# A recommendation tower on one core: a third gram slot, a repack half on GpSimd, and the first layer in single blocks

## The chip, the cores and the metric

The kernel runs on one core of one Trainium2 chip. The metric is the device time of one launch in microseconds (us), and lower is better. The engines are TensorE (PE, its weight loads PEld), VectorE (DVE), ScalarE (ACT), GpSimd (POOL) and SyncE (SP). Each runs its own list of instructions in order, and semaphores alone hold one back for another.

## The reference, cut to what matters

Each of 512 rows looks up 39 embeddings of 64 numbers, takes the dot products of all pairs (741), adds 16 dense values and runs three dense layers.

```
e = stack([tbl_f[ids[:, f]] for f in range(39)], axis=1)      # 512 x 39 x 64
gram = einsum('bfd,bgd->bfg', e, e)
z = gram[:, row, col]                                         # pairs above the diagonal: 741
h = concatenate([z, dense_ctx], axis=1)                       # 512 x 757
h = maximum(h @ W_top1 + b_top1, 0)                           # 512
h = maximum(h @ W_top2 + b_top2, 0)                           # 256
y = h @ W_top3                                                # 512 x 1
```

The tables hold 1000 to 125,000 rows.

## The kernel before

The batch is cut into four tiles of 128 rows. The order of the work is one list written out by hand, `STEPS`, which TensorE, VectorE and ScalarE each walk through, doing their own part of every step; SyncE and GpSimd have lists of their own. A step is one of these:

- `hot` s: the look-up of one of the 21 smallest tables, for all 512 rows, as a product with one-hot words. SyncE loads the table (L290) and its ids (L281). ScalarE turns the ids into offsets within a chunk, two halves per table (`place_ids`, L400, write at L408); VectorE compares these with 0, 1, 2, ... (`prepare_hot`, L360; the blocks at L370, 4 or 5 of them) and splits the f32 table into three bf16 parts (second part L364, third part L374); TensorE multiplies (`look_up`, L466, L479). Four tables make a set, which ScalarE copies to `embT` (L389). Sixteen products on zeros (L569) precede the first look-up.
- `turn` (t, k): the other 18 tables are gathered by GpSimd, row by row, with one indirect DMA per table and tile (L332), 72 in all, in groups of 8, 8 and 2 per tile. TensorE transposes a group (L498) into one of two `turn_ps` banks, and ScalarE, with VectorE for turns behind the last look-up, copies it to `embT` (L338, L346, L389).
- `gram` t: the pair products of a tile, in 6 batches of 5 or 6 pairs, each for two halves (L502, L516). A batch goes to one of two PSUM slots (`gram_bank`, L216, two banks each), ScalarE takes one half out and VectorE the other (`take_grams`, L349, writes at L389 and L356).
- When a tile's gram is out, `repack` (L253, DMA at L258) moves it to `zT` in the layout of the first layer, 12 DMAs a tile, 6 for each half s. SyncE issues all of tiles 0 to 2; for tile 3 SyncE issues four, ScalarE two and GpSimd six.
- `l1` (t, half): two of the four output blocks of the first layer for a tile, 7 products a block, each two instructions in the trace (L521, L535), into the two `wide_ps` banks by turns, taken out by ScalarE (L411, L417).
- `l2` and `l3` v: second (L540, L549) and third (L553, L557) layer, for tiles 0 to 2 together (v = 0) and for tile 3 (v = 1). The result is stored by SyncE (L317).
- `fill`: four products on zeros into `wide_ps[0]` (L564).

Behind the look-ups the order before is: gram 0, turn (2,0), gram 1, turn (2,1), fill, turn (2,2), gram 2, turn (3,0), first layer of tiles 0 and 1 and half of 2, turn (3,1), the other half of 2, turn (3,2), gram 3, second and third layer of tiles 0 to 2, first layer of tile 3, second and third layer of tile 3.

GpSimd's list is the 72 gathers in the order of the tiles and then its repack. SyncE's is the table and id loads (each waits for its buffer), the layers' weights, the repacks, the store.

## Time and profile before

| | us |
|---|---|
| median of 3 runs | 143.37 |
| lowest and highest | 142.12, 143.58 |
| the profiled execution | 142.25 |
| span of its profile | 140.43 |

The view in order of time has for each engine a line per run of equal instructions: start, length, engine, source line, operation, result and operands, count, and in brackets how long the engine had been idle and what released it. SPq and ACTq are the issue of DMAs. A DMA's landing is not its issue: the list of DMA issues gives the median time between the two.

### The profile page before, as it was taken

The numbers are of one execution on the slowest core, as the hardware profiler recorded it, in microseconds if no ns is written. First come the engines' busy times: TensorE is split into PE (matmuls) and PEld (weight loads), VectorE is DVE, ScalarE is ACT, GpSimd is POOL, SyncE is SP. The second block draws the span as 40 slices with busy tenths as digits, with TensorE's granted clock in tenths as the row PEclk, the third lists the DMA queues.
The fourth block names the chain that finished last, engine by engine and source line by source line (L and its number), as shares of the span: only waits on it lengthen the run. The fifth ranks groups of instructions, "written<-read, shape, count | busy, mean of one in ns | idle before, by whom it ended". The sixth has DMA issues, their size and how long they took to land.

```text
span 140.4 us, 4526 instructions
## 1 busy us (share of the span) xinstructions
PE 130.7 (93%) x1948; PEld 116.6 (83%) x1948; DVE 80.2 (57%) x172; ACT 70.1 (50%) x132; POOL 80.6 (57%) x84
## 2 busy tenths in 40 slices
PE   5979999999999999999998997999796897999994
PEld 2359999998999999999988995999795896953992
DVE  1299999999999999999104777470000024600000
ACT  4369385777878193683044777472222144622222
POOL 1677778778788788877877787777820000071000
DMA  4898886767867756479671132233321000031000
GB/s 135 241 317 248 222 247 193 233 187 204 277 204 216 206 169 176 133 218 327 149 173 34 33 85 62 68 92 79 81 58 54 0 0 5 0 89 43 0 0 1
DMA packets 11889, 18.46 MB, mean 131 GB/s; under 512 B 3922, under 2 KB 5609, under 8 KB 11869
## 3 DMA queue, kind: packets, MB, share of 16 engines
q1 hardware_dynamic: 9057, 15.22, 35.8%
q0 software_dynamic: 2496, 2.59, 9.5%
q10 hardware_dynamic: 316, 0.36, 0.8%
q8 instruction: 15, 0.25, 0.7%
q14 instruction: 5, 0.04, 0.1%
HBM read 16.37 MB, written 0.00 MB: 117 GB/s over the span
## 4 chain that ended last, share of the span: by engine, by line
PE 77%; SPq 11%; DMA 4%; ACT 3%; issue 1%; DVE 1%; ACTq 0%
PE gram_ps L479 44%; PE gram_ps L516 13%; SPq L258 11%; PE wide_ps L535 9%; PE gram_ps L549 5%; PE turn_ps L498 3%; DMA shared<-ids_hot 3%; PE turn_ps L557 1%; DMA zT<-hot_words 1%; ACT embT L389 1%; DVE hot_words L370 1%; ACT chunk_of L408 1%; PE wide_ps L564 1%; ACT hot_words L389 0%; ACTq L432 0%
## 5 line engine op out<-in xcount | busy, mean ns | idle before, releaser
L332 POOL DMA_INDIRECT emb<-tbl,idx x72 | 77.1, 1071 | 24.9 <-issue 21.6
L479 PE MATMUL gram_ps<-hot_words,shared 125*64 125x256 bf16 x1116 | 62.5, 273 | 1.0 <-DVE hot_words L370 1.0
L479 PEld LDWEIGHTS gram_ps<-hot_words,shared 125*64 125x64 bf16 x1116 | 60.0, 110 | 3.1 <-DVE hot_words L370 1.5
L370 DVE TENSOR_SCALAR hot_words<-chunk_of 125x1024 bf16<-125x1024 f16 x93 | 34.9, 437 | 1.9 <-ACT chunk_of L408 1.9
L408 ACT ACTIVATE chunk_of<-shared,first_row 125x512 f16<-125x512 int32 x42 | 27.5, 712 | 7.9 <-DMA shared<-ids_hot 7.7
L535 PE MATMUL wide_ps<-zT,w_sb 128*128 128x128 f32 x224 | 26.1, 276 | 2.5 <-DMA zT<-hot_words 1.8
L535 PEld LDWEIGHTS wide_ps<-zT,w_sb 128*128 128x128 f32 x224 | 25.4, 192 | 3.6 <-DMA zT<-hot_words 2.0
L516 PE MATMUL gram_ps<-embT 64*78 64x78 f32 x512 | 21.3, 233 | 2.7 <-ACT embT L389 2.4
L516 PEld LDWEIGHTS gram_ps<-embT 64*78 64x78 f32 x512 | 19.9, 146 | 4.6 <-issue 2.4
L389 ACT ACTIVATE embT<-turn_ps 64x256 f32<-64x256 f32 (+1 forms) x36 | 13.5, 375 | 9.1 <-PE turn_ps L498 8.4
L364 DVE TENSOR_TENSOR shared<-shared 125x512 f32<-125x512 f32 (+1 forms) x21 | 15.5, 736 | 2.8 <-DMA shared<-tbl 2.8
L417 ACT ACTIVATE h<-wide_ps,b_sb 128x128 f32<-128x128 f32 x16 | 5.9, 368 | 21.3 <-PE wide_ps L535 19.1
L346 DVE COPY embT<-turn_ps 64x256 f32<-64x256 f32 (+1 forms) x12 | 4.5, 379 | 20.9 <-PE turn_ps L498 20.6
L374 DVE TENSOR_TENSOR shared<-shared 125x512 f32<-125x512 f32 (+1 forms) x21 | 15.4, 733 | 0.0
L258 POOL DMA_DIRECT2D zT<-last_gram x6 | 3.1, 527 | 20.7 <-DVE last_gram L356 20.7
L356 DVE COPY shared<-gram_ps 78x390 f32<-78x390 f32 (+1 forms) x12 | 7.0, 587 | 10.9 <-PE gram_ps L516 10.0
L389 ACT ACTIVATE embT<-gram_ps 128x1024 f32<-128x1024 f32 (+1 forms) x6 | 6.6, 1104 | 11.8 <-PE gram_ps L479 11.8
L389 ACT ACTIVATE shared<-gram_ps 78x390 f32<-78x390 f32 (+1 forms) x12 | 6.6, 546 | 4.4 <-PE gram_ps L516 3.9
L549 PE MATMUL gram_ps<-h,w_sb 128*128 128x384 f32 (+1 forms) x32 | 7.4, 384 | 0.0
L569 PE MATMUL gram_ps<-h 128*128 128x512 bf16 x16 | 6.0, 560 | 1.5 <-DVE h L377 1.5
L549 PEld LDWEIGHTS gram_ps<-h,w_sb 128*128 128x128 f32 x32 | 4.9, 191 | 2.0
L498 PE MATMUL turn_ps<-ident,emb 128*128 128x128 f32 x36 | 6.4, 287 | 0.0
(20 smaller groups left out, 29.0 us busy)
## 6 DMA issues: line engine op xcount, KB each, us to landing
shared<-ids_hot SPq DMA_DIRECT2D x9, 512.0 KB, 5.0
shared<-tbl SPq DMA_DIRECT2D x12, 224.0 KB
shared<-tbl SPq DMA_DIRECT2D x9, 280.0 KB
w_sb<-w SPq DMA_DIRECT2D x7, 256.0 KB
emb<-tbl,idx POOLq DMA_INDIRECT x72, 3.9
shared<-ids_hot SPq DMA_DIRECT2D x2, 256.0 KB
w_sb<-w SPq DMA_DIRECT2D x1, 512.0 KB
shared<-tbl SPq DMA_DIRECT2D x12, 26.0 KB
```

The costliest lines, as they stand in the source:

```text
L258: eng.dma_start(zT[at:at + rows, t, s, 0:n, :].rearrange("r c j -> r (c j)"), src.rearrange("r c j -> r (c j)")).then_inc(done, 16)
L332: pool.indirect_dma_start(out=emb[:, DIM * row:DIM * (row + 1)], out_offset=None, in_=tables[ORDER[GROUP_AT[k] + i]], in_offset=bass.Indir ...
L364: nc.vector.tensor_tensor(parts[:, i, 1, 0:kc, :], parts[:, i, 0, 0:kc, :], upper[:, i, 0, 0:kc, :, 1], ALU.subtract).then_inc(second_made, 1)
L370: ins = nc.vector.tensor_scalar(hot[:, s % AHEAD, k:kc:kc // 2, :], chunk_of[:, s % AHEAD, :, :], float(k), None, ALU.is_equal)
L374: nc.vector.tensor_tensor(parts[:, i, 2, 0:kc, :], parts[:, i, 1, 0:kc, :], upper[:, i, 1, 0:kc, :, 1], ALU.subtract).then_inc(parts_made, 1)
L389: return nc.scalar.activation(dst, src, ACT.Copy)
L408: nc.scalar.activation(chunk_of[:, s % AHEAD, half, :], ids_all[0:TP, n % LOT_RING, s - LOTS[n][0], :], ACT.Identity, bias=first_row[:, ki ...
L479: ins = nc.tensor.matmul(gram_ps[g % 2][DIM * h:DIM * h + DIM, at:at + 256].rearrange("d (t b) -> d t b", t=TILES), upper[:, i, a, k, :, 1 ...
L498: ins = nc.tensor.transpose(turn_ps[n % TURN_RING][0:width, TILE * j:TILE * (j + 1)], emb[:, at:at + width], ident[:, :])
L516: ins = nc.tensor.matmul(gram_bank(q, h)[0:GW, GW * c:GW * (c + 1)], pair, pair, start=True, stop=True)
L535: ins = nc.tensor.matmul(l1_ps(m).rearrange("p (s j) -> p s j", s=2), w1_sb[:, c, 128 * m:128 * (m + 1)], zT[:, t, :, c, :], start=(c == 0 ...
L549: ins = nc.tensor.matmul(l2_ps(v, m), w2_sb[:, k, 128 * m:128 * (m + 1)], h1[:, k, columns(v)], start=(k == 0), stop=(k == M1 - 1))
```

## The change

- `gram_bank` counts batches over all tiles, in a ring of three: the third slot is the pair of `wide_ps` banks. The waits follow: a batch waits for the eviction of the third before it; the gram of tile 3 waits, ahead of its third batch, for the last block of tile 2; the first layer of tiles 0 and 3 waits for the eviction of all gram batches.
- GpSimd issues the six repack DMAs of half 1 of tile 0, behind its gathers of tile 2; SyncE no longer does.
- VectorE makes the second half of the first table's chunk, behind the first table's third part.
- `l1` steps hold one block. The order behind the look-ups is: turn (2,0), gram 0, gram 1, turns (2,1) and (2,2), gram 2, first layer of tiles 0 and 1, turn (3,0), two blocks of tile 2, turn (3,1), a block, turn (3,2), a block, gram 3, second layer of tiles 0 to 2, two blocks of tile 3, third layer of tiles 0 to 2, two blocks of tile 3, second and third layer of tile 3. The fill is gone.

```diff
-FILL_PRODUCTS = 4
+GRAM_RING = 3
...
+def layer1_of(t):
+    return [("l1", t, m) for m in range(M1)]
...
-         + hots(14, 16) + turns(1, 1) + hots(17, 17) + turns(1, 2) + hots(18, 20)
-         + [("gram", 0)] + turns(2, 0) + [("gram", 1)] + turns(2, 1) + [("fill",)] + turns(2, 2) + [("gram", 2)]
-         + turns(3, 0) + [("l1", 0, 0), ("l1", 0, 1), ("l1", 1, 0), ("l1", 1, 1), ("l1", 2, 0)] + turns(3, 1) + [("l1", 2, 1)]
-         + turns(3, 2) + [("gram", 3), ("l2", 0), ("l3", 0), ("l1", 3, 0), ("l1", 3, 1), ("l2", 1), ("l3", 1)])
+         + hots(14, 16) + turns(1, 1) + hots(17, 17) + turns(1, 2) + hots(18, 20) + turns(2, 0)
+         + [("gram", 0), ("gram", 1)] + turns(2, 1, 2) + [("gram", 2)] + layer1_of(0) + layer1_of(1) + turns(3, 0)
+         + [("l1", 2, 0), ("l1", 2, 1)] + turns(3, 1) + [("l1", 2, 2)] + turns(3, 2) + [("l1", 2, 3)]
+         + [("gram", 3), ("l2", 0), ("l1", 3, 0), ("l1", 3, 1), ("l3", 0), ("l1", 3, 2), ("l1", 3, 3), ("l2", 1), ("l3", 1)])
...
-        def gram_bank(q, h):
-
-            return gram_ps[q % 2][:, 512 * h:512 * h + 512]
+        def gram_bank(n, h):
+
+            if n % GRAM_RING < 2:
+                return gram_ps[n % GRAM_RING][:, 512 * h:512 * h + 512]
+            return wide_ps[h]
...
-                eng.wait_ge(chunk_of_made, 2 * (LOTS[n - LOT_RING][-1] + 1))
+                eng.wait_ge(chunk_of_made, 2 * LOTS[n - LOT_RING][-1] + 1)
+                if n == LOT_RING:
+                    eng.wait_ge(first_chunk_made, 1)
...
                 repack(sp, t, 0, BLOCKS, repacked[t])
-                repack(sp, t, 1, BLOCKS, repacked[t])
+                if t not in repacked_by_pool:
+                    repack(sp, t, 1, BLOCKS, repacked[t])
...
-            repack(pool, TILES - 1, 1, BLOCKS, repacked_by_pool)
+                if t == 2:
+                    repack(pool, 0, 1, BLOCKS, repacked_by_pool[0])
+            repack(pool, TILES - 1, 1, BLOCKS, repacked_by_pool[TILES - 1])
...
+            def third_part(s):
+
+                i, kc = s % RING, KC[s]
+                dve.wait_ge(second_made, s + 1)
+                nc.vector.tensor_tensor(parts[:, i, 2, 0:kc, :], parts[:, i, 1, 0:kc, :], upper[:, i, 1, 0:kc, :, 1],
+                                        ALU.subtract).then_inc(parts_made, 1)
...
-                dve.wait_ge(chunk_of_made, 2 * (s + 1))
+                if s == 0:
+                    third_part(s)
+                    dve.wait_ge(first_row_made, 1)
+                    dve.wait_ge(ids_lot_in[0], 16)
+                    nc.vector.tensor_scalar(chunk_of[:, 0, 1, :], ids_all[0:TP, 0, 0, :],
+                                            first_row[:, KC_KINDS.index(kc), 1:2], None, ALU.add).then_inc(first_chunk_made, 1)
+                    dve.wait_ge(first_chunk_made, 1)
+                dve.wait_ge(chunk_of_made, 2 * s + 1)
...
-                dve.wait_ge(second_made, s + 1)
-                nc.vector.tensor_tensor(parts[:, i, 2, 0:kc, :], parts[:, i, 1, 0:kc, :], upper[:, i, 1, 0:kc, :, 1],
-                                        ALU.subtract).then_inc(parts_made, 1)
+                if s > 0:
+                    third_part(s)
...
-                for half in range(2):
+                for half in range(2 if s else 1):
                     place_ids(s, half)
...
-                    if n >= 2:
+                    if n >= GRAM_RING:
                         for h in range(2):
-                            pe.wait_ge(gram_out[h], n - 1)
+                            pe.wait_ge(gram_out[h], n - GRAM_RING + 1)
+                    if t == TILES - 1 and n % GRAM_RING == 2 and q < GRAM_RING:
+                        pe.wait_ge(h1_out, M1 * t)
...
-            def layer1(t, half):
+            def layer1(t, m):
...
+                if t == 0 or t == TILES - 1:
+                    pe.wait_ge(gram_out[m % 2], GRAM_BATCHES * (TILES if t else TILES - 1))
+                if M1 * t + m >= 2:
+                    pe.wait_ge(h1_out, M1 * t + m - 1)
...
-                    pe.wait_ge(gram_out[h], GRAM_BATCHES * TILES - 1 + v)
+                    pe.wait_ge(gram_out[h], GRAM_BATCHES * TILES - 2 + v)
...
-            def fill():
```

## Rows read from the trace of the kernel before

**Rows 1.** The page, part 1: busy us, share of the span, instructions.

```profile
PE 130.7 (93%) x1948; PEld 116.6 (83%) x1948; DVE 80.2 (57%) x172; ACT 70.1 (50%) x132; POOL 80.6 (57%) x84
```

**Rows 2.** Stretches: length, busy PE, PEld, DVE, ACT, POOL, clock, DMA share, GB/s.

```profile
8.50:56.00 47.50, 47.49 (x833) 45.46 (x835) 47.50 (x106) 31.64 (x54) 37.13 (x35) 1.00 0.75 219
73.50:140.40 66.90, 59.70 (x798) 52.58 (x798) 18.64 (x36) 26.62 (x59) 25.64 (x30) 1.00 0.17 41
```

**Rows 3.** Order of time on PE behind the look-ups.

```profile
74.19 5.37 PE L516 MATMUL gram_ps<-embT 64*78 64x78 f32 x128 [0.74 <-ACT embT L389]
79.49 0.66 PE L498 MATMUL turn_ps<-ident,emb 128*128 128x128 f32 x4
...
85.88 1.03 PE L564 MATMUL wide_ps<-h 128*128 128x512 bf16 x4
...
87.83 1.91 PE L516 MATMUL gram_ps<-embT 64*78 64x78 f32 x48 [0.82 <-ACT embT L389]
89.92 3.44 PE L516 MATMUL gram_ps<-embT 64*78 64x78 f32 x80 [0.18 <-DVE hot_words L356]
...
93.79 6.42 PE L535 MATMUL wide_ps<-zT,w_sb 128*128 128x128 f32 x56
100.95 6.52 PE L535 MATMUL wide_ps<-zT,w_sb 128*128 128x128 f32 x56 [0.75 <-DMA zT<-shared]
109.25 3.39 PE L535 MATMUL wide_ps<-zT,w_sb 128*128 128x128 f32 x28 [1.77 <-DMA zT<-hot_words]
...
117.17 5.34 PE L516 MATMUL gram_ps<-embT 64*78 64x78 f32 x128 [0.85 <-ACT embT L389]
122.53 5.40 PE L549 MATMUL gram_ps<-h,w_sb 128*128 128x384 f32 x16
127.86 1.55 PE L557 MATMUL turn_ps<-h,w_sb 128*1 128x384 f32 x4
```

**Rows 4.** Order of time at the start: PE, then ACT and DVE.

```profile
1.46 6.02 PE L569 MATMUL gram_ps<-h 128*128 128x512 bf16 x16 [1.46 <-DVE h L377]
8.51 16.15 PE L479 MATMUL gram_ps<-hot_words,shared 125*64 125x256 bf16 x288 [1.03 <-DVE hot_words L370]
...
5.46 1.33 ACT L408 ACTIVATE chunk_of<-shared,first_row 125x512 f16<-125x512 int32 x2 [2.30 <-DMA shared<-ids_hot]
7.19 1.34 ACT L408 ACTIVATE chunk_of<-shared,first_row 125x512 f16<-125x512 int32 x2 [0.40 <-DMA shared<-ids_hot]
...
4.20 0.69 DVE L364 TENSOR_TENSOR shared<-shared 125x512 f32<-125x512 f32 x1 [2.79 <-DMA shared<-tbl]
6.82 1.63 DVE L370 TENSOR_SCALAR hot_words<-chunk_of 125x1024 bf16<-125x1024 f16 x4 [1.93 <-ACT chunk_of L408]
```

**Rows 5.** POOL in order of time, and its DMAs from issue to landing.

```profile
102.08 0.95 POOL L332 DMA_INDIRECT emb<-tbl,idx  x1 [0.31 <-issue]
123.75 3.12 POOL L258 DMA_DIRECT2D zT<-last_gram  x6 [20.71 <-DVE last_gram L356]
...
emb<-tbl,idx POOLq DMA_INDIRECT x72, 3.9
...
DMA to landing us min/median/max: 2.0/2.2/2.3
```

**Rows 6.** ACT in order of time, about the turns of tile 2.

```profile
80.19 0.85 ACT L389 ACTIVATE embT<-turn_ps 64x256 f32<-64x256 f32 x2
...
85.45 0.56 ACT L389 ACTIVATE shared<-gram_ps 78x390 f32<-78x390 f32 x1 [0.33 <-PE gram_ps L516]
86.08 1.54 ACT L389 ACTIVATE embT<-turn_ps 64x256 f32<-64x256 f32 x4
```

**Rows 7.** SP's repack issues in order of time; the last landing, from the chain.

```profile
80.26 18.91 SPq L258 DMA_DIRECT2D zT<-shared  x24
99.27 8.87 SPq L258 DMA_DIRECT2D zT<-hot_words  x12
...
107.52 1.69 DMA zT<-hot_words
```

More of the change, by code:

```diff
@@ L227, in dlrm_kernel @@
         first_row_made = sem("first_row_made")
+        first_chunk_made = sem("first_chunk_made")
         chunk_of_made = sem("chunk_of_made")
@@ L240, in dlrm_kernel @@
         repacked = [sem(f"repacked{t}") for t in range(TILES)]
-        repacked_by_pool = sem("repacked_by_pool")
+        repacked_by_pool = {t: sem(f"repacked_by_pool{t}") for t in (0, TILES - 1)}
         l1_done = sem("l1_done")
@@ L353, in take_grams @@
                 eng.wait_ge(gram_done[h], GRAM_BATCHES * t + q + 1)
-                src = gram_bank(q, h)[0:GW, 0:GW * len(pr)].rearrange("r (j n) -> r n j", n=GW)
+                src = gram_bank(GRAM_BATCHES * t + q, h)[0:GW, 0:GW * len(pr)].rearrange("r (j n) -> r n j", n=GW)
                 at = HALF_PAIRS * h + pr[0]
@@ L409, in place_ids, with take_l1 @@
                                      ACT.Identity, bias=first_row[:, kind, half:half + 1]).then_inc(chunk_of_made, 1)
-            def take_l1(t, half):
+            def take_l1(t, m):
                 if t == 0:
                     act.wait_ge(small_in, 16 * 4)
-                for m in (2 * half, 2 * half + 1):
-                    act.wait_ge(l1_done, M1 * t + m + 1)
-                    nc.scalar.activation(h1[:, m, TILE * t:TILE * (t + 1)], l1_ps(m), ACT.Relu, bias=b1_sb[:, m:m + 1])\
-                        .then_inc(h1_out, 1)
+                act.wait_ge(l1_done, M1 * t + m + 1)
+                nc.scalar.activation(h1[:, m, TILE * t:TILE * (t + 1)], l1_ps(m), ACT.Relu, bias=b1_sb[:, m:m + 1])\
+                    .then_inc(h1_out, 1)
             def take_l2(v):
@@ L515, in gram @@
                             pair = embT[DIM * h:DIM * h + DIM, t, GW * j:GW * (j + 1)]
-                            ins = nc.tensor.matmul(gram_bank(q, h)[0:GW, GW * c:GW * (c + 1)], pair, pair,
+                            ins = nc.tensor.matmul(gram_bank(n, h)[0:GW, GW * c:GW * (c + 1)], pair, pair,
                                                    start=True, stop=True)
@@ L519, in gram @@
                                 ins.then_inc(gram_done[h], 1)
-            def layer1(t, half):
-                if t == 0:
+            def layer1(t, m):
+                if t == 0 and m == 0:
                     pe.wait_ge(w1_in, 16 * CHUNKS)
                     pe.wait_ge(dense_in, 16 * (DENSE_CHUNKS + 2))
-                if t < TILES - 1:
-                    pe.wait_ge(repacked[t], 16 * 2 * REPACKS)
-                else:
-                    pe.wait_ge(repacked[t], 16 * REPACKS)
-                    pe.wait_ge(repacked_by_pool, 16 * REPACKS)
-                for m in (2 * half, 2 * half + 1):
-                    if M1 * t + m >= 2:
-                        pe.wait_ge(h1_out, M1 * t + m - 1)
-                    for c in range(CHUNKS):
-                        ins = nc.tensor.matmul(l1_ps(m).rearrange("p (s j) -> p s j", s=2),
-                                               w1_sb[:, c, 128 * m:128 * (m + 1)], zT[:, t, :, c, :],
-                                               start=(c == 0), stop=(c == CHUNKS - 1))
-                    ins.then_inc(l1_done, 1)
+                if m == 0:
+                    if t in repacked_by_pool:
+                        pe.wait_ge(repacked[t], 16 * REPACKS)
+                        pe.wait_ge(repacked_by_pool[t], 16 * REPACKS)
+                    else:
+                        pe.wait_ge(repacked[t], 16 * 2 * REPACKS)
+                if t == 0 or t == TILES - 1:
+                    pe.wait_ge(gram_out[m % 2], GRAM_BATCHES * (TILES if t else TILES - 1))
+                if M1 * t + m >= 2:
+                    pe.wait_ge(h1_out, M1 * t + m - 1)
+                for c in range(CHUNKS):
+                    ins = nc.tensor.matmul(l1_ps(m).rearrange("p (s j) -> p s j", s=2),
+                                           w1_sb[:, c, 128 * m:128 * (m + 1)], zT[:, t, :, c, :],
+                                           start=(c == 0), stop=(c == CHUNKS - 1))
+                ins.then_inc(l1_done, 1)
             def layer2(v):
@@ L559, in layer3 @@
                 ins.then_inc(l3_done, 1)
-            def fill():
-                for _ in range(FILL_PRODUCTS):
-                    nc.tensor.matmul(wide_ps[0][:, 0:512], zero_words[:, 0:128], zero_words[:, 512:1024], start=True, stop=True)
             pe.wait_ge(warm_zeros, 1)
@@ L580, in _ @@
                     layer2(step[1])
-                elif step[0] == "l3":
+                else:
                     layer3(step[1])
-                else:
-                    fill()
 def kernel(**inputs):
```

## The prediction

> **What bounds the kernel now.** First the page's busy shares [rows 1]: TensorE works 130.7 of 140.4 us, far above every other engine, so another engine matters only where TensorE waits for it. Then the table of stretches [rows 2]: in the table look-ups (8.5 to 56) TensorE is busy 47.49 of 47.50 us, from 73.5 to the end 59.70 of 66.90. What can be had without taking work off TensorE lies in those last 67 us and ahead of 8.5. Last the order of time on TensorE [rows 3], where the brackets are the waits. After 73.4 it idles 0.74 (copy of the last set), 0.82 and 0.18 (gram of tile 2), 0.75 and 1.77 (repack DMAs of tiles 1 and 2) and 0.85 (copies of the last turn): 5.1 us. In the first 8.5 us it idles 1.03 behind its warm-up [rows 4]. VectorE is as full as TensorE until 56 [rows 2], so what the look-ups lose at their start is never caught up.
>
> **The change part by part.** All times are of the profiled execution: 142.25 us, of which 140.43 are the span.
>
> *Start.* ScalarE makes both halves of the first chunk (1.33 us from 5.46), then VectorE four one-hot blocks (1.63 from 6.82), then TensorE starts at 8.51 [rows 4]. Now VectorE makes the second half itself. Its queue: the second part, 4.20 to 4.89; the third part, as long, to about 5.55; then the added operation, which no row shows. Bounds: 0.20 (half of one 1024-element one-hot, 1.63/4) and 0.69 (the two-operand subtraction over 512 elements). I take 0.55, nearer the latter, since this too reads 512 words of four bytes. It ends at 6.1, ScalarE's single half at 5.46+0.67=6.13, and the one-hots start at 6.2: 0.6 gained, 0.5 to 0.65 by the bounds. All that is queued behind the added waits on VectorE needs this chunk anyway; SyncE's next lot of ids waits for both halves as before and goes 0.6 earlier. The second table's one-hots need ScalarE's chunk of 7.19+1.34=8.53, which VectorE reaches at about 8.9, so the 0.6 carries through the look-ups. The first product moves to 7.9, still behind the warm-up's end at 7.48.
> The Trainium skill (VectorE: DVE Perf Modes, Mode 2×_2P) says that an operation with one source tensor in SBUF runs two elements a cycle, four-byte ones too; by it the added operation is an estimated 0.27 us and a fixed part, ScalarE's half decides, and the gain is 0.65. The 0.69 is for two sources and doesn't settle it.
>
> *First turn of tile 2 ahead of the first gram.* TensorE waits 0.74 there. The turn (0.6 of the row's 0.66; the rest overlaps) goes into that wait and leaves its place between two grams at 79.49: 0.6 gained [rows 3]. Its gathers must have landed by 72.9. A gather takes 1.25 us (0.95 and 0.3 idle); they were issued 28 of these ahead of the last gather (102.08), at 67.1, and land 3.9 later, at 71.0 [rows 5]. Its copies (0.85 [rows 6]) are out before the first gram batch (1.0) ends.
>
> *Fill removed, the other two turns of tile 2 together.* The fill (1.03) lies beside ScalarE's work: last eviction from 85.45, turn copies 86.08 to 87.62, gram at 87.83 [rows 3, 6]. That chain stays; the 1.54 us of copies hold 0.85 for the first pair and so 0.69 for a pair a quarter as wide. Put together without the fill they lose 0.1, between 0 and 0.25. TensorE then idles some 1.4 us there. Gathers: the last of tile 2 is 18 gathers ahead of 102.08, at 79.58, landed at 83.5; its turn comes at 84.8.
>
> *Third slot.* A gram batch takes 5.37/6=0.9 us, an eviction 0.56 [rows 3, 6]; with two slots the one wait is the 0.18 at 89.92. Gain 0.15, between 0 and 0.2. The price comes behind it: the last batch of tile 2 now lies in the first layer's banks, so the first layer waits for its eviction, 0.6 us (0.56 and the hand-overs), a place that the turn of tile 3 used to fill. That turn comes later in full: +0.6. The same wait in the gram of tile 3 (third batch, for the layer's last block) costs nothing, as two batches go ahead of it.
>
> *Repack half to GpSimd.* SyncE issues 24 repack DMAs in 18.91 us and 12 in 8.87 [rows 7], 0.74 to 0.79 each, back to back; the waits of 0.75 and 1.77 are its lateness. TensorE's new order of time, from the rows' durations (gram 5.3, block 6.42/4=1.6): grams of tiles 0 and 1 from 73.6 to 84.25, gram of tile 2 from 86.45 to 91.8, first layer of tile 0 from 92.4, of tile 1 from 98.8, turn at 105.3, tile 2 from 105.9, turns at 109.1 and 111.3, gram of tile 3 at 113.0. SyncE with six DMAs fewer: tile 0 from 79.6 to 84.1, tile 1 (its gram is evicted at 84.85) to 93.8, tile 2 to 102.9, the last issue at 102.2, landed 1.69 later at 103.9. Wanted: tile 2 at 105.9, tile 1 long before. Both waits go, 2.5 gained, 2.0 to spare. GpSimd comes to its six at 79.58+0.95=80.5, when the gram of tile 0 is evicted, so the added wait is nothing; they take 3.1, as the six of tile 3 did [rows 5]. All 18 gathers of tile 3 queue behind them: the last lands at 102.08+3.9+3.2=109.2, its turn is wanted at 111.3; the group before lands at 106.7, wanted at 109.1. Hidden by 2 us.
>
> *First layer in single blocks.* The last turn now stands ahead of the last block, so its copies (the wait of 0.85) run beside that block: 0.85 gained.
>
> *End.* The third layer of tiles 0 to 2 (1.55) used to stand between the second layer and the first layer of tile 3. Now the latter follows the second layer at once, 5.4 us behind the last gram [rows 3]. Its data: GpSimd starts 1.24 behind the gram's end (122.51), issues the last of six at 123.75+2.6=126.35, and that lands 2.2 later [rows 5], 6.05 behind the gram. A wait of 0.65 opens, and the third layer's 1.4 follows instead of covering it, 0.15 shorter, as ScalarE's result is then long there. Cost 0.5, between 0 and 0.7.
>
> **Sum:** -0.6-0.6-0.1-0.15+0.6-2.5-0.85+0.5=-3.7 us. From 142.25 that is 138.55. The median of the runs shown is 143.37, 1.1 above that execution, and would give 139.7. I take the middle of the two footings, 142.8 before and 139.1 after.
>
> **The rivals.**
> 1. *The repack stays the bound.* For it: GpSimd's DMAs now share the engines with SyncE's. Against: the DMA share is 0.17 there [rows 2] and the slowest pace in the rows, 0.79, uses up 24 x 0.05=1.2 of the 2.0 us. At 0.9 each tile 2 comes 3.8 later, a wait of 1.8: 140.9.
> 2. *The last gathers are late.* If the six DMAs cost a gather's 1.25 each, tile 3 comes 7.5 instead of 3.1 later, and its turns wait 2.3: 141.4. Against it: the 3.12 for the same six.
> 3. *TensorE's clock falls where the fill was* (the slower side). Place: the idle 1.4 us ahead of tile 2's gram, and the 0.6 at the banks. Price: each us of full-speed work done at 1.2 GHz costs one more. It turns the change into a loss once over 3.7 us of work run so; the gram of tile 2 alone is 5.3, giving 144.4. Against: TensorE idled 1.77 ahead of 109.25, and the granted clock is 1.00 (2.4 GHz) from 73.5 to the end [rows 2].
> The Trainium skill (TensorE: Matmul & The Clock Gate, A second HAM failure mode: psum-queue depth-cycling) tells of a kernel whose short idle pieces between groups of matmuls made the clock swing between its two levels, which speaks for keeping the fill. This trace disagrees so far: 5.1 us of such pieces, and 1.00 throughout.
>
> **How the numbers follow.** Forecast 0.72, rival 1 0.11, rival 2 0.06, rival 3 0.05, and 0.06 for other mixtures near 142. The likeliest case spans 137.9 to 140.3: its bounds (0.6 either way) around the two footings. The range for 8 in 10 is 137.7 to 141.4 and takes in the first two rivals. A measurement of this kernel tells 1% (1.4 us) from no change, as its three runs lie that far apart. Faster by over 1%: the forecast, most of rival 1, little of rival 2: 0.82. Within 1%: 0.12. Slower: 0.06.
>
> **What would show it.** Right: the first look-up product near 7.9; no DMA named as what the first layer waits for in tiles 1 and 2; a wait of 0.6 for an eviction ahead of the first layer of tile 0; the gram of tile 3 at 113.0 instead of 117.17; a DMA wait near 0.65 ahead of the first layer of tile 3; granted clock 1.00. Wrong: waits for repacks or gathers between 98 and 113, a granted clock below 1.00 behind 86, or look-ups that start early but then wait for VectorE.

## The result, and the profile after

The changed kernel takes 135.83 us (median of 4 runs, 135.38 to 136.74) against 142.75 for the kernel before (4 runs on the same chip, 141.97 to 143.58): a ratio of 0.952, interval 0.943 to 0.961. The forecast was 139.1, its range 137.7 to 141.4, so the sign was right, but the gain was 6.9 us, not 3.7, and the time lies below the range. The profiled execution took 135.44 us, of which 133.6 are the span, 6.8 less than before. Ratios and their intervals leave out executions that took over 1.5% longer than the fastest of the same kernel; medians include them.

The page, part 1, of the changed kernel, answers to [rows 1]:

```profile
PE 126.9 (95%) x1944; PEld 115.1 (86%) x1944; DVE 80.5 (60%) x173; ACT 69.2 (52%) x131; POOL 83.6 (63%) x90
```

The four fill products (x1948 to x1944), one activation less and one vector operation more, and six DMA issues more on GpSimd are the whole of the change in the work, by these counts. The stretches of [rows 2] after the change (length, busy PE, PEld, DVE, ACT, POOL, clock, DMA share, GB/s):

```profile
8.50:56.00 47.50, 47.50 (x841) 46.08 (x839) 47.50 (x107) 32.32 (x54) 37.24 (x34) 1.00 0.73 217
73.40:133.60 60.20, 55.15 (x790) 50.14 (x790) 18.39 (x36) 25.71 (x58) 28.71 (x36) 1.00 0.19 45
```

Behind 73.4 TensorE was busy 59.70 us before and 55.15 now. Of these 4.55 the fill explains 1.03 and the turn moved ahead of 73.4 some 0.6. The other 2.9 are the surprise of this study: no other product was taken off TensorE, and yet its *busy* time fell. The order of time on TensorE, which answers to [rows 3] and [rows 4]:

```profile
1.46 6.56 PE L593 MATMUL gram_ps<-h 128*128 128x512 bf16 x16 [1.46 <-DVE h L402]
7.95 15.91 PE L503 MATMUL gram_ps<-hot_words,shared 125*64 125x256 bf16 x288
...
72.58 0.66 PE L522 MATMUL turn_ps<-ident,emb 128*128 128x128 f32 x4
73.39 1.91 PE L542 MATMUL gram_ps<-embT 64*78 64x78 f32 x48 [0.15 <-ACT embT L414]
75.13 0.87 PE L542 MATMUL wide_ps<-embT 64*78 64x78 f32 x20
...
82.51 0.76 PE L522 MATMUL turn_ps<-ident,emb 128*128 128x128 f32 x5
84.93 1.91 PE L542 MATMUL gram_ps<-embT 64*78 64x78 f32 x48 [1.65 <-ACT embT L414]
...
90.33 12.74 PE L563 MATMUL wide_ps<-zT,w_sb 128*128 128x128 f32 x112 [0.70 <-ACT hot_words L414]
...
103.35 3.29 PE L563 MATMUL wide_ps<-zT,w_sb 128*128 128x128 f32 x28
...
110.24 1.91 PE L542 MATMUL gram_ps<-embT 64*78 64x78 f32 x48
...
114.88 5.43 PE L577 MATMUL gram_ps<-h,w_sb 128*128 128x384 f32 x16
120.99 3.36 PE L563 MATMUL wide_ps<-zT,w_sb 128*128 128x128 f32 x28 [0.68 <-DMA zT<-last_gram]
```

The two repack waits of [rows 3] are gone, and so is the copy wait ahead of the gram of tile 3. Three waits stand where the forecast put them: 1.65 ahead of the gram of tile 2 (1.4 forecast), 0.70 ahead of the first layer (0.6), 0.68 for the last repack (0.65). Cut at the same marks, the two spans differ so (start to start, us):

| stretch | before | after | difference | forecast |
|---|---|---|---|---|
| to the start of the first gram | 74.19 | 73.39 | -0.80 | -0.6 |
| grams of tiles 0 and 1, with the turn between them before | 11.19 | 9.12 | -2.07 | -0.6 for the turn, and a share of the slot's |
| turns of tile 2 | 2.45 | 2.42 | -0.03 | -0.1 |
| gram of tile 2 | 5.46 | 4.70 | -0.76 | a share of the slot's |
| from there to the gram of tile 3 | 23.88 | 20.61 | -3.27 | +0.6-2.5-0.85=-2.75 |
| gram of tile 3 | 5.36 | 4.64 | -0.72 | a share of the slot's |
| from there to the end | 17.90 | 18.72 | +0.82 | +0.5 |
| sum | | | -6.83 | -3.7 |

With the 0.6 of the turn taken off the second line (0.59 from 79.49 to 80.08 before), the four grams lost 1.47+0.76+0.72=2.95 us. The forecast for the third slot was 0.15, with 0.2 as its upper bound.

Where these 2.95 us were hidden shows in the evictions. ScalarE in order of time, in the gram of tile 1 of the kernel before:

```profile
82.94 0.56 ACT L389 ACTIVATE shared<-gram_ps 78x390 f32<-78x390 f32 x1 [0.35 <-PE gram_ps L516]
83.78 0.51 ACT L389 ACTIVATE shared<-gram_ps 78x390 f32<-78x390 f32 x1 [0.28 <-PE gram_ps L516]
84.61 0.51 ACT L389 ACTIVATE shared<-gram_ps 78x390 f32<-78x390 f32 x1 [0.33 <-issue]
```

and of the changed kernel:

```profile
80.51 0.56 ACT L414 ACTIVATE shared<-wide_ps 78x390 f32<-78x390 f32 x1
81.21 0.51 ACT L414 ACTIVATE shared<-gram_ps 78x390 f32<-78x390 f32 x1
81.91 0.51 ACT L414 ACTIVATE shared<-gram_ps 78x390 f32<-78x390 f32 x1 [0.19 <-PE gram_ps L542]
```

The starts are 0.84 us apart before and 0.70 after, for the same batch of five pairs. The 0.70 is the pace of the products (20 of them from 75.13 to 75.83). With two slots a slot was refilled every 2 x 0.84=1.68 us: fill 0.70, eviction some 0.55, and a rest of 0.43, which no row shows and which is taken here for the hand-overs between the engines. Two fills are 1.40, so TensorE stopped 0.28 in each cycle, 0.14 per batch. No row shows that stop, since the modelled ends of matmuls overlap the next start by more than that (75.13+0.87 is 76.00, and the next row starts at 75.83). Weight loads do show it. A stretch inside the first gram, before:

```profile
74.20:79.50 5.30, 5.28 (x129) 4.99 (x129) 2.96 (x5) 2.72 (x5) 3.86 (x5) 1.00 0.14 30
```

and inside the last gram, after:

```profile
110.30:114.80 4.50, 4.50 (x129) 4.50 (x128) 2.88 (x5) 3.08 (x6) 0.00 (x0) 1.00 0.01 4
```

Matmuls read 5.28 of 5.30 busy before, weight loads 4.99; after, both read 4.50 of 4.50. The Trainium skill (Trainium Kernel Development and Optimization, Performance Expectations) warns of just this: the busy time of matmuls is a bad measure because they are pipelined, and that of the weight loads a good one. This trace agrees in the direction: the missing 0.31 in PEld was there to see, though it shows less than half of the 0.7 to 0.8 that each gram lost.

### The profile page after: what moved, and what is told of

It reads as the page before. It is cut to its first block, busy times and chain, and to the rows that moved or that the text cites. A ratio compares the mean times of both kernels' runs of the same rounds, so it can differ in the third digit from the quotient of the medians.

```text
span 133.6 us, 4524 instructions
## 1 busy us (share of the span) xinstructions
PE 126.9 (95%) x1944; PEld 115.1 (86%) x1944; DVE 80.5 (60%) x173; ACT 69.2 (52%) x131; POOL 83.6 (63%) x90
## 4 chain that ended last, share of the span: by engine, by line
PE 90%; ACT 2%; DMA 2%; SPq 2%; issue 1%; DVE 1%
PE gram_ps L503 46%; PE wide_ps L563 19%; PE gram_ps L542 10%; PE gram_ps L593 5%; PE wide_ps L542 4%; PE turn_ps L522 3%; DMA zT<-last_gram 2%; SPq L265 2%; ACT embT L414 2%; PE gram_ps L577 1%; PE turn_ps L585 1%; DVE last_gram L368 0%; ACT hot_words L414 0%; DVE h L402 0%; ACT h L448 0%
## 5 line engine op out<-in xcount | busy, mean ns | idle before, releaser
L433 ACT ACTIVATE chunk_of<-shared,first_row 125x512 f16<-125x512 int32 x41 | 26.8, 712 | 7.9 <-DMA shared<-ids_hot 7.7
L542 PE MATMUL gram_ps<-embT 64*78 64x78 f32 x352 | 13.9, 230 | 1.8 <-ACT embT L414 1.8
L542 PEld LDWEIGHTS gram_ps<-embT 64*78 64x78 f32 x352 | 13.0, 147 | 2.4 <-issue 1.9
L593 PE MATMUL gram_ps<-h 128*128 128x512 bf16 x16 | 6.6, 597 | 1.5 <-DVE h L402 1.5
L542 PE MATMUL wide_ps<-embT 64*78 64x78 f32 x160 | 7.0, 230 | 0.0
L593 PEld LDWEIGHTS gram_ps<-h 128*128 128x128 bf16 x16 | 2.2, 140 | 5.4 <-issue 3.9
L542 PEld LDWEIGHTS wide_ps<-embT 64*78 64x78 f32 x160 | 6.3, 147 | 0.0
```

Source lines behind the costliest of these rows:

```text
L433: nc.scalar.activation(chunk_of[:, s % AHEAD, half, :], ids_all[0:TP, n % LOT_RING, s - LOTS[n][0], :], ACT.Identity, bias=first_row[:, ki ...
L542: ins = nc.tensor.matmul(gram_bank(n, h)[0:GW, GW * c:GW * (c + 1)], pair, pair, start=True, stop=True)
L593: nc.tensor.matmul(gram_ps[0][:, 0:512], zero_words[:, 0:128], zero_words[:, 512:1024], start=True, stop=True)
```

## The experiments

The theory after the result: the third slot takes a stop out of every gram batch and is worth about 2.9 us; the repack half and the order are worth about what was forecast, but only together. The rivals: the grams got faster for another reason (the order, the missing turn between them), or the parts act alone.

**The slot alone taken out.** Everything else of the change stays:

```diff
-GRAM_RING = 3
+GRAM_RING = 2
...
-                    pe.wait_ge(gram_out[h], GRAM_BATCHES * TILES - 2 + v)
+                    pe.wait_ge(gram_out[h], GRAM_BATCHES * TILES - 1 + v)
```

> The changed kernel with two gram slots instead of three, all else kept (the first layer's waits too). Theory: the slot sets the pace of the gram. With two slots a batch of five pairs starts every 0.84 us, because fill, hand-over and eviction of one slot take twice that; with three it starts every 0.70. So each of the four grams grows by some 0.72 us, back to about 5.3, and the time by 2.7 to 2.9 us against the changed kernel. Rival (the prediction's step): TensorE's own work sets the pace and the third slot saves only single waits, so +0.15 to 0.2 us, and the grams stay near 4.6.

Measured: 139.01 us, ratio to the kernel before 0.975 (0.965 to 0.985), so 3.2 above the changed kernel; its span of 137.6 is 4.0 longer, of which 0.64 lie ahead of the first gram. TensorE in order of time:

```profile
74.03 10.64 PE L542 MATMUL gram_ps<-embT 64*78 64x78 f32 x256 [0.15 <-ACT embT L414]
...
86.99 3.81 PE L542 MATMUL gram_ps<-embT 64*78 64x78 f32 x88 [1.62 <-ACT embT L414]
91.21 1.63 PE L542 MATMUL gram_ps<-embT 64*78 64x78 f32 x40 [0.41 <-DVE hot_words L368]
...
113.46 5.37 PE L542 MATMUL gram_ps<-embT 64*78 64x78 f32 x128
```

Two grams take 10.57 us from 74.03 to the turn at 84.60, as before, and the last 5.39; together with the gram of tile 2 the four are 3.35 longer than in the changed kernel. The slot it is, and the upper bound of 0.2 us was too small by a factor of about fifteen. Without the slot's pace the change comes out at 139.0, close to the forecast of 139.1: the other terms were right in their sum, though not each of them (the table above).

**The slot alone put into the kernel before**, the fill dropped, all else as it was:

```diff
-FILL_PRODUCTS = 4
+GRAM_RING = 3
...
-         + [("gram", 0)] + turns(2, 0) + [("gram", 1)] + turns(2, 1) + [("fill",)] + turns(2, 2) + [("gram", 2)]
+         + [("gram", 0)] + turns(2, 0) + [("gram", 1)] + turns(2, 1) + turns(2, 2) + [("gram", 2)]
...
+            if n % GRAM_RING < 2:
+                return gram_ps[n % GRAM_RING][:, 512 * h:512 * h + 512]
+            return wide_ps[h]
...
```

> The kernel before with the third gram slot alone (and without the fill, which uses the same bank). Theory: the grams shrink to about 4.6 us as in the changed kernel, but SyncE's repack, which is back to back, starts only 0.7 earlier, so the first layer of tile 2 comes 0.7 earlier and the wait ahead of it grows from 1.8 to about 3.2; with 0.7 of the last gram the whole gains 1.3 to 1.6 us of the 2.9. Rival A: the slot is worth 2.9 by itself, in any order. Rival B (the prediction's step): 0.2.

Measured: 140.46 us, ratio 0.984 (0.974 to 0.994): 2.3 us gained. That lies between the theory's 1.3 to 1.6 and rival A's 2.9, and the interval (0.9 to 3.7 us) takes in both; it leaves out rival B's 0.2. TensorE in order of time:

```profile
91.27 0.63 PE L500 MATMUL turn_ps<-ident,emb 128*128 128x128 f32 x4 [0.73 <-DMA emb<-tbl,idx]
...
107.27 5.02 PE L541 MATMUL wide_ps<-zT,w_sb 128*128 128x128 f32 x28 [2.07 <-DMA zT<-hot_words]
```

The grams run at the new pace, but part of the gain turns into waits for what now comes late: the gathers of tile 3 (0.73, a new wait) and the repack of tile 2 (2.07 instead of 1.77). And the 28 products behind the longest wait take 5.02 us instead of 3.39 [rows 3]. The stretches there show why:

```profile
107.20:109.00 1.80, 1.73 (x8) 1.73 (x9) 0.00 (x0) 0.00 (x0) 0.00 (x0) 0.54 0.00 0
109.00:111.00 2.00, 2.00 (x12) 2.00 (x12) 0.00 (x0) 0.36 (x1) 0.00 (x0) 0.56 0.00 0
```

The granted clock is 0.54 and 0.56 behind the 2.07 us of idle time, close to the lower level of 1.2 GHz. That is rival 3 of the prediction, at another place.

**The repack half alone put into the kernel before:**

```diff
-                repack(sp, t, 1, BLOCKS, repacked[t])
+                if t not in repacked_by_pool:
+                    repack(sp, t, 1, BLOCKS, repacked[t])
...
+                if t == 2:
+                    repack(pool, 0, 1, BLOCKS, repacked_by_pool[0])
...
```

> The kernel before with half 1 of tile 0's repack on GpSimd, and nothing else. Theory: the waits of 0.75 and 1.77 ahead of the first layer of tiles 1 and 2 go, but GpSimd's six issues put the gathers of tile 3 off by 3.1 us, and in the old order its first turn stands right behind the gram of tile 2 at 93.3, while those gathers then land at about 95.5: a new wait of some 2 us. Together a gain of 0.3 to 0.8 us. Rival: the 2.5 us of the two waits are gained in the old order as well.

Measured: 143.08 us beside 142.74 for the kernel before, without an interval. Two of its four executions have a granted clock of 0.988 and 0.976 and took 143.97 and 145.82 us; the two at 1.00 took 141.34 and 142.19, and the four at 1.00 of the kernel before on the same chip 141.49 to 142.74. The spans of the profiles are equal, 140.4. So no gain shows, and the 0.3 to 0.8 expected is not borne out, though two executions cannot exclude it. TensorE in order of time:

```profile
96.33 0.63 PE L501 MATMUL turn_ps<-ident,emb 128*128 128x128 f32 x4 [2.40 <-DMA emb<-tbl,idx]
96.80 15.80 PE L538 MATMUL wide_ps<-zT,w_sb 128*128 128x128 f32 x140
```

and the stretch from the wait on:

```profile
94.00:100.00 6.00, 3.67 (x33) 3.70 (x34) 1.42 (x3) 1.76 (x4) 4.48 (x6) 1.00 0.30 72
```

Both repack waits of [rows 3] are gone, as the forecast worked out, and a wait of 2.40 for the gathers of tile 3 has taken their place: in the old order the first turn of tile 3 stands ahead of the first layer, and its gathers queue on GpSimd behind the six repack DMAs. The 2.5 us belong to the repack half *and* to the new place of that turn; the half alone brings nothing that these runs can measure. The granted clock stays at 1.00 behind this wait of 2.40, where it fell behind one of 2.07 in the run with the slot alone.

**The repack half alone taken out of the change** (SyncE issues all 12 of tile 0 again):

```diff
-        repacked_by_pool = {t: sem(f"repacked_by_pool{t}") for t in (0, TILES - 1)}
+        repacked_by_pool = {t: sem(f"repacked_by_pool{t}") for t in (TILES - 1,)}
...
-                if t == 2:
-                    repack(pool, 0, 1, BLOCKS, repacked_by_pool[0])
```

> The changed kernel with half 1 of tile 0's repack back on SyncE. Theory: with the faster grams the first layer is wanted earlier, so SyncE's twelve issues more matter more than the 2.5 us in the kernel before: tile 1 lands at about 98.5 and is wanted at 96.6, tile 2 lands at about 107.3 and is wanted some 1.5 earlier: +3.5 to 4 us against the changed kernel. Rival: the prediction's 2.5.

Measured: 140.20 us, ratio 0.981 (0.971 to 0.991), 4.4 above the changed kernel, nearer to the theory than to the rival's 2.5. SyncE's issues, then the wait on TensorE, in order of time:

```profile
79.27 18.43 SPq L265 DMA_DIRECT2D zT<-shared  x24
97.80 8.87 SPq L265 DMA_DIRECT2D zT<-hot_words  x12
...
107.78 3.39 PE L561 MATMUL wide_ps<-zT,w_sb 128*128 128x128 f32 x28 [1.66 <-DMA zT<-hot_words]
```

In the changed kernel the same two rows of SyncE, and GpSimd's six, are:

```profile
78.83 13.93 SPq L265 DMA_DIRECT2D zT<-shared  x18
92.86 8.87 SPq L265 DMA_DIRECT2D zT<-hot_words  x12
...
80.32 3.11 POOL L265 DMA_DIRECT2D zT<-shared  x6
```

The last repack of tile 2 is issued 4.9 us earlier, but TensorE also comes to it 4.4 earlier (103.35 for 107.78), so that only 0.5 of the 2.0 us to spare is left: the grams' gain has used up the rest. The six DMAs on GpSimd cost 3.11 us as forecast. Of the 4.9 earlier, 4.5 are the six DMAs (18.43 us of issues against 13.93) and 0.44 is an earlier start. In this execution of the kernel without the half the gram of tile 2 also ran at a granted clock of 0.50 to 0.74 between 86 and 90, and that need not have lengthened it: the wait of 1.66 behind it ends with a repack that SyncE issues back to back, and an earlier gram would have made that wait longer.

**The start taken back** (ScalarE makes both halves of the first chunk again; the lines of VectorE's part are left out here):

```diff
...
-                for half in range(2 if s else 1):
+                for half in range(2):
...
```

> The changed kernel with the start of the kernel before (ScalarE makes both halves of the first chunk, the first table's third part behind its one-hots). Theory: the start gave 0.8 us, 0.56 to the first product and 0.24 more because VectorE now has a lead and no longer holds TensorE for some 0.05 between tables; so +0.8 against the changed kernel, first product at 8.5, first turn at 24.6. Rival (the prediction's step): the lead makes no difference, +0.55 to 0.6.

Measured: 136.28 us, ratio 0.960 (0.950 to 0.970): 0.45 above the changed kernel, 0.3 in the span. The first look-up product, to be set beside 7.95 above:

```profile
8.20 15.99 PE L492 MATMUL gram_ps<-hot_words,shared 125*64 125x256 bf16 x288 [0.58 <-DVE hot_words L386]
```

The landing of the first ids varies between executions: ScalarE starts on them at 4.86 to 5.72. From that start to the first one-hot it is 1.36 or 1.37 us with the old start in each of four profiles, and 0.82 or 0.83 with the new one in eight of ten (0.99 in the other two, where the ids are early and VectorE's queue comes last). So 0.54 is what the edit gives at the one-hots, near the 0.6 forecast. Less of it arrives in this pair of profiles, 0.25 at the first product and 0.33 at the first gram, and the medians can't tell 0.45 from any of these. The theory's further 0.24 from VectorE's lead does not show: from the first product to the first gram it is 65.52 us here and 65.44 in the changed kernel. VectorE's added operation took 0.60 us (0.55 taken) straight behind another operation, and 0.49 in the three profiles where VectorE had stood idle ahead of it. These are rows of the changed kernel:

```profile
5.34 0.60 DVE L389 TENSOR_SCALAR chunk_of<-shared,first_row 125x512 f16<-125x512 int32 x1
6.08 1.48 DVE L396 TENSOR_SCALAR hot_words<-chunk_of 125x1024 bf16<-125x1024 f16 x4
```

The one-hots are done at 7.56, and TensorE starts at 7.95: now the end of the warm-up decides, as the sixteen products end at 8.02 here instead of 7.48. So the next run shortens the warm-up. This holds for this one profile: in the five others with sixteen products and the new start TensorE stands idle for 0.40 to 1.24 us between the warm-up and the first look-up.

**Two warm-up products fewer:**

```diff
-WARM_PRODUCTS = 16
+WARM_PRODUCTS = 14
```

> The changed kernel with 14 warm-up products instead of 16. Theory: in the profile of the changed kernel the warm-up ends at 8.02, behind the first one-hots (7.56), and sets the first product (7.95); with two fewer the first product comes at about 7.6, -0.35 us. Rival A: TensorE is still at its lower level then, its first products take twice as long, and nothing is gained or up to 0.4 lost. Rival B: VectorE holds TensorE between the first tables, and the 0.35 is lost there.

Measured: 135.40 us, ratio 0.949 (0.942 to 0.957), 0.4 below the changed kernel, too little to be told from it. The wait is at the one-hots again, and the first 288 products take 15.91 us as in the changed kernel, so neither rival shows:

```profile
7.77 15.91 PE L503 MATMUL gram_ps<-hot_words,shared 125*64 125x256 bf16 x288 [0.99 <-DVE hot_words L396]
```

**The third layer of tiles 0 to 2 back ahead of the first layer of tile 3:**

```diff
-         + [("gram", 3), ("l2", 0), ("l1", 3, 0), ("l1", 3, 1), ("l3", 0), ("l1", 3, 2), ("l1", 3, 3), ("l2", 1), ("l3", 1)])
+         + [("gram", 3), ("l2", 0), ("l3", 0)] + layer1_of(3) + [("l2", 1), ("l3", 1)])
```

> The changed kernel with the third layer of tiles 0 to 2 back ahead of the first layer of tile 3. Theory: the end lost 0.85 us against the kernel before (18.72 instead of 17.9 us from the end of the last gram), because the first layer of tile 3 now waits 0.68 for its repack with nothing to fill it; with the third layer in that place the wait goes: -0.8 us against the changed kernel. Rival: the third layer then waits for ScalarE's copy of the second layer and the gain is under 0.3.

Measured: 135.69 us, ratio 0.948 (0.937 to 0.959): no change in the median. TensorE in order of time, about the gram of tile 2 and at the end:

```profile
83.83 0.30 PE L522 MATMUL turn_ps<-ident,emb 128*128 128x128 f32 x1 [0.90 <-ACT embT L414]
84.95 2.49 PE L542 MATMUL gram_ps<-embT 64*78 64x78 f32 x48 [0.82 <-DVE embT L358]
...
116.76 5.43 PE L577 MATMUL gram_ps<-h,w_sb 128*128 128x384 f32 x16
...
123.60 6.52 PE L563 MATMUL wide_ps<-zT,w_sb 128*128 128x128 f32 x56
```

From 116.76 to the end (134.7) it is 17.9 us, as before the change, against 18.72 with it; the DMA wait of 0.68 is gone. That is the 0.8 expected, and the end's order is a loss in the change. But this execution lost more in the gram of tile 2. The stretches there:

```profile
82.30:85.00 2.70, 0.98 (x9) 0.61 (x8) 1.97 (x5) 1.96 (x5) 2.40 (x5) 1.00 0.33 84
...
86.00:88.00 2.00, 2.00 (x38) 2.00 (x36) 1.17 (x2) 1.12 (x2) 1.39 (x3) 0.52 0.35 91
88.00:90.00 2.00, 2.00 (x42) 2.00 (x41) 0.68 (x2) 0.68 (x2) 1.70 (x2) 0.63 0.29 71
```

The last turn of tile 2 did not join the one ahead of it but came 0.90 later. The copy named had no bearing on it, as that turn's bank had been free since 73.83. What it waited for are its two gathers: the last was issued at 79.76 and landed 3.9 us later, at 83.7, while in the changed kernel's profile it was issued at 79.38 and landed 2.6 later. Then the clock fell, and the gram took 6.3 us (from 84.95 to the first layer at 92.22, less 0.94 of idle time ahead of that) instead of 4.70.

**The gram's spare slot as the middle one of the ring,** so that the last batch of a tile lies in banks of its own and the first layer need not wait for its eviction:

```diff
-            if n % GRAM_RING < 2:
-                return gram_ps[n % GRAM_RING][:, 512 * h:512 * h + 512]
+            if n % GRAM_RING != 1:
+                return gram_ps[n % GRAM_RING // 2][:, 512 * h:512 * h + 512]
             return wide_ps[h]
...
-                    pe.wait_ge(gram_out[m % 2], GRAM_BATCHES * (TILES if t else TILES - 1))
+                    pe.wait_ge(gram_out[m % 2], GRAM_BATCHES * (TILES if t else TILES - 1) - 1)
...
```

> The changed kernel with the first layer's banks as the second slot of the ring instead of the third, so that the last batch of tile 2 lies elsewhere. Theory: the wait of 0.70 ahead of the first layer of tile 0 is the eviction of just that batch, and goes: -0.65 us, and no other wait takes its place, as that tile's repack landed long before. Rival: the first layer then waits for another thing (ScalarE, still evicting, takes its blocks out late): under 0.2.

Measured: 135.80 us, ratio 0.952 (0.943 to 0.961): no change. TensorE in order of time:

```profile
84.21 0.30 PE L522 MATMUL turn_ps<-ident,emb 128*128 128x128 f32 x1 [1.01 <-DVE embT L358]
...
90.00 12.74 PE L563 MATMUL wide_ps<-zT,w_sb 128*128 128x128 f32 x112
...
103.47 3.39 PE L563 MATMUL wide_ps<-zT,w_sb 128*128 128x128 f32 x28 [0.29 <-DMA zT<-hot_words]
```

The wait of 0.70 ahead of the first layer is gone, so it was that eviction. Of it 0.29 comes back as a wait for the repack of tile 2, which shows directly that the spare time there is down to some tenths; and the late last turn took the rest (its last gather landed 3.9 us behind its issue at 80.21).

**The changed kernel again, and the three edits together.** The changed kernel without an edit, on the same chip as the rest of this paragraph:

> The changed kernel itself, for more executions on the chip of the next three. Theory: its executions differ by about 1% because the last two gathers of tile 2 land between 81.8 and 84.5 us (as the profiles of the runs so far show) while their turn is wanted at 82.5, and where they are late TensorE idles long enough ahead of the gram of tile 2 that the granted clock falls to half. So a spread of 135.2 to 136.8, and a granted clock of 0.98 to 0.99 in some executions. Rival: the spread comes from the start alone (ids that land early or late), and the granted clock is 1.00 in all.

Measured: 136.64 us over eight executions, 135.70 to 138.85, so four lie above the spread expected. The granted clock was 0.987 to 0.988 in three of the eight and 1.00 in the others, as the theory has it; that late gathers are the reason is not shown, as the one profile of these eight has a clock of 1.00 and no late turn. Nor is a lower clock special to the change: in the same round on the same chip the kernel before shows 0.988 in eight of its ten executions. With fourteen warm-up products, the third layer ahead and the middle bank at once (the expectations behind call it three_mends):

> The changed kernel with the third layer first at the end, the first layer's banks as the second slot of the ring, and 14 warm-up products. By their traces these are worth 0.8, 0.6 and 0.2 us: about 134.2, 1.6 below the changed kernel. Rival: the first layer of tile 2 now waits for SyncE's repack by what the bank gained (the run with the middle bank alone showed a wait of 0.29 there), and the sum is 1.0 or less: 134.8.

Measured: 134.45 us over six executions, 134.06 to 134.97, clock 1.00 in all: each lies below each of the changed kernel's eight, by 0.7 at least, and the median is 1.4 below the 135.83 of the first timing and 2.2 below the 136.64 of this round, in which the lower clock of three executions has a part. It lies between the theory's 134.2 and the rival's 134.8, and is the best version of the study. TensorE in order of time:

```profile
84.79 1.07 PE L542 MATMUL gram_ps<-embT 64*78 64x78 f32 x24 [1.34 <-DVE embT L358]
...
90.53 12.74 PE L563 MATMUL wide_ps<-zT,w_sb 128*128 128x128 f32 x112 [0.60 <-ACT hot_words L414]
...
115.08 5.43 PE L577 MATMUL gram_ps<-h,w_sb 128*128 128x384 f32 x16
```

The end takes 133.0-115.08=17.9 us, 0.8 less than in the change. The middle bank's gain does not show in this execution: ScalarE and VectorE stood idle for 1.31 and 1.19 us until 89.3, the last batch of that gram took TensorE 1.33 us instead of 0.90, and the wait of 0.60 is there. The repeat of the changed kernel has such a stop at the same place (a wait of 1.40 ahead of the first layer), and so has the run with the repack half alone, where the gram of tile 2 took 6.24 us instead of 5.46. What stops all three engines is not settled.

Two rivals for that version, both on the stretch ahead of the gram of tile 2, where TensorE idles. The fill put back between the turns:

```diff
...
-turns(2, 1, 2) + [("gram", 2)]
+turns(2, 1) + [("fill",)] + turns(2, 2) + [("gram", 2)]
...
```

> As three_mends, with the fill of the kernel before back between the two turns that precede the gram of tile 2. Theory: the fill costs nothing where the gathers are early, as ScalarE's copies take as long, and holds TensorE's clock where they are late, so the slower executions go: same lowest time as three_mends, median 0.3 to 0.7 us lower, granted clock 1.00 in all. Rival: it only puts off the second turn, and the median is 0 to 0.5 higher.

Measured: 134.76 us (134.59 to 135.76), nothing gained, as the rival has it. Whether the fill holds the clock was not put to the test, as none of the six executions without it had a lower one. And the first of the two turns moved between the halves of the gram ahead, so that its copies run under products:

```diff
-         + [("gram", 0), ("gram", 1)] + turns(2, 1, 2) + [("gram", 2)]
+         + [("gram", 0), ("gram", 1, 0, 3)] + turns(2, 1) + [("gram", 1, 3, GRAM_BATCHES)] + turns(2, 2) + [("gram", 2)]
...
```

> As three_mends, with the gram of tile 1 cut in two and the larger turn of tile 2 between the halves. Theory: the 1.65 us ahead of the gram of tile 2 are ScalarE's last eviction and both copies one behind the other; with the larger copies (0.85) beside the second half of the gram the gram of tile 2 starts about 0.8 earlier where the gathers are early, and the idle piece is short enough that the clock stays: 0.6 to 0.9 below three_mends. Rival: ScalarE falls behind in its evictions by the same 0.85 and the gathers of the last two tables bound the start: under 0.2.

Measured: 135.17 us (134.69 to 136.2), 0.7 above. The gram of tile 2 still waits 1.19 us. The releaser named is an eviction of VectorE (L368), which had ended at 84.44; behind it in the same queue stand VectorE's copies of the last turn, until 85.04, and the gram starts at 85.25. So the larger copies went, and the eviction and the smaller copies now end last. Counted from the first look-up product, this gram starts at 77.15 us here and at 77.10 without the cut.

## Why the prediction was wrong, and what of it was right

The direction was right, and the time lies outside the range because of one term, the third slot. The terms, in order:

- *Start:* right in size, with some luck in the profile. The first product comes 0.56 earlier, but 0.20 of that is an earlier landing of the first ids (ScalarE starts on them at 5.26 instead of 5.46). By the same step in several profiles the edit gives 0.54, for 0.6 forecast. The upper bound of 0.65 was not reached: ScalarE's single half took 0.72, not 0.67, and it is named as what the one-hots wait for in five of the ten profiles. By the first gram the 0.56 had grown to 0.80; no run settles why.
- *First turn of tile 2 into the set wait:* right. The wait of 0.74 is 0.15, the turn stands in it: from the start of the last look-ups to the first gram it is 10.75 us in both profiles.
- *Fill and turns:* right, 0.03 for 0.1. The wait of 1.65 took the fill's place.
- *Third slot:* this is the step that failed. The prediction read the gram's 0.9 us a batch as the time of the products, and the one bracketed wait of 0.18 as all that a slot could give back. But 0.9 was the pace of the slots; the products alone take some 0.77 on average (4.64/6), and a stop of 0.14 per batch stood in no bracket. The runs show 2.95 us in the trace for the 0.15 forecast, and 3.2 in the median where the slot is taken out. Of the prediction's signs this is the one that missed: the gram of tile 3 starts at 110.24 instead of 113.0. [Rows 3] had a hint: in the gram of tile 2 the first 48 products, two batches that wait for no slot, take 1.91 us, 40 ns each, and the 80 behind them 3.44, 43 ns each, though the long run has less of the modelled end in it. And [rows 6] showed an eviction with 0.33 us of idle time ahead of it, waiting for TensorE: here the taker waited for the maker and the maker for the taker, and the slot count was the limit.
- *Wait in the first layer's banks:* right, 0.70 for 0.6; the run with the middle bank shows that it was that eviction.
- *Repack half:* the waits went as worked out, and the six DMAs cost 3.11 on GpSimd. The term is not the half's own: alone it gains nothing measurable, and needs the new place of the first turn of tile 3. The 2.0 us to spare shrank to about 0.5, since the grams came faster and SyncE did not.
- *Single blocks:* right, the wait of 0.85 is gone. This and the repack waits together gave 3.27 with the bank wait in, for 2.75 forecast; a removed wait takes with it the modelled end of the product ahead (0.1 to 0.16 each), from which the idle time is counted.
- *End:* 0.82 for 0.5, just above the bound of 0.7. The DMA wait was 0.68 as forecast; with the modelled end of the product ahead it cost 0.78, the third layer became 0.10 shorter instead of 0.15, and the first layer, now in two pieces, took 0.17 longer, which the prediction did not count.
- *Rivals:* 1 and 2 did not come about in the changed kernel, though of the 2.0 us to spare that each had, about 0.5 is left at the repack of tile 2 and 1.0 at the last gather of tile 3 (issued at 105.07, landed 2.4 later, its turn at 108.48). Rival 3 is real and too small: the clock did fall in the gram of tile 2 of two experiments and in the first layer of a third, and the changed kernel shows 0.987 or 0.988 instead of 1.00 in four of its twelve executions, but the loss is one to two microseconds (1.63 for the 28 products, 1.6 in that gram), not the five that it was priced at. Nor does it belong to the change: the kernel before, with its fill, shows 0.976 to 0.988 in three of seven executions in each of two rounds and 0.988 in eight of ten in a third. The prediction's argument against this rival, 1.00 throughout, rested on the one execution that was profiled. "Granted clock 1.00", which the prediction named as a sign of being right, held in the profile and not in every execution.

## What to carry to other kernels

A busy TensorE is not a TensorE at its pace: before calling a product-and-eviction loop bound by its products, compare the rhythm of the evictions with the time of the products per slot, and the weight loads' busy time with the stretch; if the taker idles between evictions and a slot's cycle is longer than all the fills in the ring, another slot is worth up to the difference, once in every cycle (0.28 us for two batches here). Where three parts each remove a wait, price them in the order in which they come together: moving the DMAs without moving the turn was worth nothing measurable, and every gain upstream is paid from the slack of what feeds the next stage.

## What had not been expected of the hardware

The clock's fall does not follow from the length of the idle pieces alone. It stayed at 1.00 behind single waits of 1.62 to 1.78 us in eight profiles and behind one of 2.40 in the run with the repack half alone, and fell to 0.54 behind one of 2.07. Behind two waits of 0.90 and 0.82 with one product between them it fell to 0.52, and behind 0.94 and 0.82 to 0.50 (the run with the half undone), while in the run with the middle bank the same two waits (1.01 and 0.82) left it at 1.00. The Trainium skill (TensorE: Matmul & The Clock Gate, A second HAM failure mode: psum-queue depth-cycling) tells of such swings in a kernel with short idle pieces; these runs agree that they occur (0.52 in the gram of tile 2), and show that with pieces as long they need not.

Also new was how near to each other things lie that a single profile shows as safe. The last two gathers of tile 2 were hidden in the changed kernel's own profile and kept their turn waiting for 0.9 and 1.0 us in two others, whose edits do not touch GpSimd's list; the last of the two landed 2.6 us behind its issue in the first, 3.9 in the others. The list of DMA issues gave the median landing of a gather as 3.9 us before [rows 5]; in the changed kernel it gives

```profile
emb<-tbl,idx POOLq DMA_INDIRECT x72, 2.5
```

The median is over all tiles, most of them gathered under the look-ups, and so it says little about the two that decide; the forecast's 3.9 held for the last of the two in two profiles, while in nine others it took 2.4 to 2.8.
